# Graph attention: the mask added by GpSimd in SBUF in seven of sixteen steps of a layer

## The diff under test

In steps 1, 3, 5, 7, 9, 11 and 13 of each of the two layers the identity product is left out. After VectorE has written the argument, GpSimd adds the mask to it in place, in SBUF, and ScalarE's exponential waits for that instead of for VectorE.

```diff
+POOL_MASKS = (1, 3, 5, 7, 9, 11, 13)
...
+            def add_masks(k, steps):
+                for u in steps:
+                    pool.wait_ge(S["arg_ready"], k * STEPS + u + 1)
+                    y = gy[:, u % YBUFS, :]
+                    pool.tensor_tensor(y, y, noedge_t[:, u % T, halves[u // T]], ALU.add).then_inc(S["gmask_ready"], 1)
+
             pool.wait_ge(S["less_one"], 2)
             cut_keys(0)
+            add_masks(0, POOL_MASKS)
             deviations(0, 1)
             pool.wait_ge(S["rstd_ready"], norms[0])
             cut_keys(1)
+            add_masks(1, POOL_MASKS)
...
                 for u in range(STEPS):
-                    act.wait_ge(S["arg_ready"], k * STEPS + u + 1)
+                    if u in POOL_MASKS:
+                        act.wait_ge(S["gmask_ready"], k * len(POOL_MASKS) + POOL_MASKS.index(u) + 1)
+                    else:
+                        act.wait_ge(S["arg_ready"], k * STEPS + u + 1)
...
-                    mm(psum[:, b, :], identb_s[:], noedge_t[:, t, halves[half]], start=True, stop=False)
+                    if u not in POOL_MASKS:
+                        mm(psum[:, b, :], identb_s[:], noedge_t[:, t, halves[half]], start=True, stop=False)
...
-                    mm(psum[:, b, :], left_rows[:, t * P:(t + 1) * P], right_rows[:, half, :], start=False, stop=True
+                    mm(psum[:, b, :], left_rows[:, t * P:(t + 1) * P], right_rows[:, half, :], start=(u in POOL_MASKS), stop=True
```

More of the change, by code:

```diff
@@ L199, in build @@
                  "wh_psum wh_ready f2_ready f1_psum f1_ready fcol_saved alone_ready alone_saved "
-                 "small less_one top_ready top_psum toprow_ready key_link keyparts_ready keys_psum keyrow_ready gscore_ready arg_ready gprob_ready "
+                 "small less_one top_ready top_psum toprow_ready key_link keyparts_ready keys_psum keyrow_ready gscore_ready arg_ready gmask_ready gprob_ready "
                  "gpv_step gout_ready elu_out result_ready mask_in gfold_ready").split()
```

## The computation

```python
def gat(h, adj, W, a):              # h = relu(layernorm(x)), 1024 x 128
    Wh = h @ W
    f1, f2 = Wh @ a[:128, 0], Wh @ a[128:, 0]
    e = leaky_relu(f1[:, None] + f2[None, :], negative_slope=0.2)
    scores = where(adj > 0, e, -9e15)
    return softmax(scores, axis=1) @ Wh
x = x + elu(gat(h, adj, L2_W, L2_a) * nodemask[:, None])
x = x + relu(gat(h, adj, L3_W, L3_a))
```

## Baseline

| | |
|---|---|
| two runs | 317.0 and 337.51 us, median 327.26 |
| profiled execution | 318.11 us; span of its slowest core 316.3 us, of the others 311.8 to 314.2 |
| TensorE busy | 295.5 us, 93% of the span |
| VectorE busy | 204.6 us, 65% |
| ScalarE busy | 146.2 us, 46% |
| GpSimd busy | 69.1 us, 22% |
| the sixteen steps | 248.0 to 272.2 us in the first layer, 287.8 to 312.1 in the second |

### One profiled run, no edit

How to read it: one execution, slowest core, us unless ns; L and a number is a source line. 1 busy time by engine, 2 the same in 40 slices (tenths; PEclk the granted TensorE clock), 3 DMA queues, 4 the chain that set the end, 5 groups by cost and what they waited for, 6 DMA issues and landing times.

```text
span 316.3 us, 4353 instructions; the slowest of 8 cores (311.8 to 316.3 us)
## 1 busy us (share of the span) xinstructions
PE 295.5 (93%) x1529; PEld 138.9 (44%) x1529; DVE 204.6 (65%) x469; ACT 146.2 (46%) x270; POOL 69.1 (22%) x65
## 2 busy tenths in 40 slices
PE   8987899999998999999999999999998799988994
PEld 3433344445223333434343443432354378653784
DVE  3785607347476789877777779730045988859882
ACT  1406326153444755464646455567622446315450
POOL 2103999993125700000000002000004000120000
PEclk9999999999799999999999999999999999999998
DMA  6999700000014501101000100000000000000000
GB/s 151 312 307 335 237 0 0 0 2 1 0 44 106 126 3 25 28 0 24 4 24 5 28 0 3 0 1 2 1 3 0 0 2 0 0 2 1 0 35 33
DMA packets 6934, 14.59 MB, mean 46 GB/s; under 512 B 1920, under 2 KB 3584, under 8 KB 6912
## 3 DMA queue, kind: packets, MB, share of 16 engines
q1 hardware_dynamic: 6144, 12.73, 13.5%
q0 software_dynamic: 768, 1.57, 2.2%
HBM read 10.58 MB, written 0.52 MB: 35 GB/s over the span
## 4 chain that ended last, share of the span: by engine, by line
PE 76%; DVE 9%; DMA 5%; ACT 4%; SPq 2%; issue 2%; POOL 0%; DVEq 0%
PE banks L1123 9%; PE banks L1302 9%; PE banks L1109 9%; PE banks L1110 8%; PE banks L1047 8%; DMA k_rows<-in_adj 5%; PE banks L953 4%; DVE junk L642 3%; PE banks L1033 2%; PE banks L1058 2%; PE banks L1201 2%; PE banks L963 2%; PE banks L907 2%; PE banks L1270 2%; SPq L302 2%
## 5 line engine op out<-in xcount | busy, mean ns | idle before, releaser
L561 DVE CUSTOM_DVE_ANT_0 junk<-banks,noedge 128x1024 bf16<-128x1024 f32 x64 | 77.5, 1224 | 23.0 <-PE banks L1047 17.9
L833 ACT ACTIVATE work<-banks 128x512 f32<-128x512 f32 x128 | 69.2, 595 | 45.0 <-PE banks L1110 44.9
L1109 PE MATMUL banks<-noedge_t,identb_s 128*128 128x512 bf16 x128 | 48.8, 381 | 0.0
L1110 PE MATMUL banks<-q_rows,k_rows 99*128 99x512 bf16 x128 | 48.6, 380 | 0.0
L335 POOL TENSOR_TENSOR rstd<-var,minus_half 128x4 f32<-128x4 f32 x8 | 8.2, 1030 | 164.4 <-DVE var L455 164.4
L1302 PEld LDWEIGHTS banks<-wh,work 128*128 128x128 f32 x256 | 31.7, 191 | 5.9 <-ACT work L888 2.1
L1123 PE MATMUL banks<-work,vp 128*32 128x512 f32 x256 | 34.0, 604 | 0.0
L1302 PE MATMUL banks<-wh,work 128*128 128x129 f32 x256 | 33.2, 278 | 0.4
L1047 PE MATMUL banks<-k_rows,q_rows 96*128 96x512 bf16 x112 | 33.1, 379 | 0.4 <-DVE rowmax L561 0.3
L888 ACT ACTIVATE work<-work 128x512 f32<-128x512 f32 x32 | 19.9, 629 | 19.7 <-DVE work L670 16.5
L670 DVE SCALAR_TENSOR_TENSOR work<-qp,fcol,banks 128x512 f32<-128x512 f32 x32 | 23.1, 744 | 5.2 <-PE banks L1270 4.9
(11 more groups left out here) (163 smaller groups left out, 391.1 us busy)
## 6 DMA issues: line engine op xcount, KB each, us to landing
stage<-in_adj SPq DMA_DIRECT2D x4, 512.0 KB, 11.4
k_rows<-in_adj SPq DMA_DIRECT2D x4, 512.0 KB, 13.7
stage<-in_adj_t SPq DMA_DIRECT2D x4, 512.0 KB, 12.9
k_rows<-in_adj_t SPq DMA_DIRECT2D x4, 512.0 KB, 13.8
q_rows<-qp SPq DMA_DIRECT2D x48, 32.0 KB, 2.0
k_rows<-kp POOLq DMA_DIRECT2D x24, 64.0 KB, 2.8
late_s<-in_late_pack SPq DMA_DIRECT2D x1, 600.0 KB, 15.3
gru_s<-in_gru_pack SPq DMA_DIRECT2D x1, 579.0 KB, 7.8
```

Of the source, the lines that this page charges most:

```text
L561: v.tensor_tensor_reduce(junk[:, n % 2, :], two_banks(bank), noedge[:, t, :], 1.0, LOWEST, ALU.add, ALU.max, rowmax[:, b, at:at + 1]).then ...
L833: a.activation(work[:, n % PROBS, :], psum[:, 4 + n % 3, :], ACT.Exp, scale=HD ** -0.5).then_inc(S["prob_ready"], 1)
L1109: mm(psum[:, 4 + n % 3, :], identb_s[:], noedge_t[:, kt, c], start=True, stop=False)
L1110: mm(psum[:, 4 + n % 3, :], k_rows[0:ROWS + PARTS, head, kt * P:(kt + 1) * P], q_rows[0:ROWS + PARTS, head, c], start=False, stop=True).th ...
```

## Measured

The edit cost 1.4% of the run time.

The kernel with the change takes 1.0145 times as long as before (95% interval 1.0104 to 1.0185), about 4.6 us more: 321.2 to 322.8 us where the kernel before took 317.0 to 317.9 us. (The medians of all executions, 341.54 us against 337.36 us, are higher, because in many of them, of either kernel, one die ran at a lower clock; all ratios here leave those out.) The profiled execution took 323.31 us, the span of its slowest core is 321.5 us.

What follows compares the result with a forecast made beforehand. Bounds alternate: VectorE's arguments and each step's chain in the first eight steps, TensorE in the second. 2 x (1.2 - 0.64) = +1.1 us on 317.0, plus a little for VectorE held up: 318.3 us, range 316.2 to 321.5.

Steps and rivals of the forecast that it cites:

- Its product starts about 1.2 us later: First half of each layer: GpSimd's pass delays step five's product with the states about 1.2 us, and everything behind it.
- the delays of steps 1 and 3: First half of each layer: the pass's delays in these steps are mostly swallowed by VectorE's own lag.
- The estimate with the handover: GpSimd's pass between argument and exponential, handover included: 1.4 us, between 1.1 and 1.9.
- give nothing: Steps 1, 3, 5, 7 of each layer: leaving out four identity products saves nothing, since TensorE waits there anyway.
- 3 x 0.21 = 0.64 us saved per layer: Steps 9, 11, 13, where TensorE is the limit: leaving out three identity products saves 0.64 us per layer.
- In the second half scores run four steps ahead, which hides it: Second eight steps of each layer: scores issued four steps ahead hide GpSimd's pass, so no delay was counted.
- The rival that the passes and VectorE hold each other up: Experiments' rival, no chance given: GpSimd and VectorE delay each other reaching SBUF; loss goes by number of passes.

## Review

### Why the prediction was wrong

The prediction said 318.3 us, +1.1 us, with 0.55 us for each of the two layers; measured was +4.6 us (ratio 1.0145; 1.0132 in a repetition), outside its range. Its direction was right, its size wasn't. It missed two terms, the late step 15 of the first layer (+1.6 us) and TensorE's clock (about +2 us on the slowest core).

- **The main cause of the outcome.** GpSimd's pass in step 13 of the first layer holds back ScalarE's exponential of that step. ELU's exponential stands behind it in ScalarE's order, VectorE's sum and the argument of step 15 stand behind that, and TensorE stands still ahead of the next stage, whereupon its clock falls on most cores. With only ELU's exponential moved ahead of step 13's and every pass still there, the kernel took 318.36 us; the changed kernel beside it took 321.1 us and the kernel before 317.25 us. So about 2.8 of some 4.2 us are gone (ratios 1.0042 and 1.0132). At full clock 1.44 us of them show, from the first argument to the last reciprocal; the rest goes with the falls of the clock between the layers, which seven cores had and none has then. What remains, about 1.3 us, is the pass itself: 2 x 1.17 us of delay in the first halves and 0.1 us of step 15, still a little late, less 1.1 us that the left-out identity products give back.
- **The sum as measured.** On the slowest core of the two profiles the way from the first argument to the last reciprocal grew from 62.86 to 67.81 us. Of the 4.95 us, 2.3 are the delay of the two first halves, 1.6 the late step 15, 2.1 the two falls of the clock, and 1.1 are saved.
- **"Its product starts about 1.2 us later" (the delay of step five): right.** It was 1.17 us in both layers, and the delays of steps 1 and 3 were indeed swallowed: the argument of step five starts 0.13 us later. The pass takes 1.15 to 1.16 us undisturbed; from the end of that argument to the start of its exponential it is 1.26 us, where it was 0.03. The estimate with the handover was 1.4, and how 1.4 us of pass become 1.2 us of delay the prediction doesn't say, so that the closeness of this term is in part luck. This rests on the trace. Beside it, the Trainium skill (GPSIMD Engine Reference, section 3.1, elementwise cycle accounting) gives about 2.6 cycles per element for an add of two tensors, which at its 1.2 GHz would be an estimate of 1.11 us for 512 elements; the trace agrees within 5%.
- **The four identity products of each first half "give nothing": right beside the passes.** With the passes and all identity products kept, the first halves took the same 12.34 us up to the argument of step 8. With the products left out and no passes they gave 0.19 us per layer.
- **"3 x 0.21 = 0.64 us saved per layer" (0.63 by its own factors): right in the second layer, 0.65 us.** In the first it was 0.43 us up to the argument of step 14, and the rest vanished behind the late step 15. With the seven products left out and no pass in their place the kernel took 315.37 us, a ratio of 0.9948, so the saving itself is real and small.
- **"In the second half scores run four steps ahead, which hides it": the step that failed.** It hides the pass from TensorE's products of that half, where 0.43 us were saved up to the argument of step 14, but not from what else stands in ScalarE's order. In the first layer ELU's exponential for the first half of the queries follows the exponential of step 13. It came at 269.44 instead of 267.00 us; VectorE's sum that needs it stands ahead of the argument of step 15, which came 3.00 us after that of step 14 instead of 1.39. The prediction put this at nothing, and it is 1.6 us. With passes in steps 9, 11 and 13 alone the kernel was no faster, 1.0026 (1.0003 to 1.0048): at full clock 1.6 us were lost against 1.1 us saved.
- **The clock: no term of the sum.** With step 15 late, TensorE stands still for 1.17 us ahead of the transposes of the next layer norm, and 0.8 to 2.7 us behind that its clock falls to 1.2 GHz for some us: 1.0 us per core on the way to the second layer. In the four profiles with a late step 15 (two of the changed kernel, one with the passes of the second half alone, one with the identity products kept) this happened on 6, 7, 3 and 3 of eight cores, in those of the four others (the kernel before, passes in the first half alone, no passes, ELU's exponential early) on none of 32. It isn't the number of products: with all identity products kept and the passes added it happened on three cores, with the products left out and no passes on none. Why some cores of an execution fall and others, with the same standstill, don't, no run shows. The slowest core sets the time, so few cores are enough.
- **What stays open.** In the first half of the second layer the clock fell too, at 1.0 to 1.3 us a time: on six and two cores in the two profiles of the changed kernel, and on one with the exponential moved. All nine falls began 0.1 to 0.4 us behind a standstill of TensorE of 1.57 us, ahead of the products of step 1, whose exponential waits for GpSimd; the kernel before has none there. So the delay of step 1, swallowed by VectorE, wasn't free for the clock. But the same standstill left the clock full in the first layer and on all cores of the kernel with only the passes of the first half, so it isn't enough by itself; where the identity products were kept it was 1.35 us, and no core fell. What else it takes was not isolated.
- **The rival that the passes and VectorE hold each other up** is worth tenths. Where VectorE's sum with both inputs in SBUF overlapped the pass of step 13, the pass took 1.54 us instead of 1.16, which is about 0.4 of the 1.6 us by which step 15 is late; in the kernel with the exponential moved such a sum took 0.99 us instead of 0.69. That every other pass kept its 1.15 to 1.17 us leaves no more to it. The Trainium skill (SBUF — State Buffer, section "Who interferes with whom") states that a VectorE instruction with two SBUF inputs contends with a GpSimd instruction that reads SBUF; the trace agrees. The arguments themselves have one input in PSUM and stayed at 744 ns; by the same section an instruction with at most one SBUF input, outside the two-port modes, doesn't contend.

### What to carry to other kernels

When a step of a chain moves to a slower engine, look at more than the consumer of its result: list what stands behind that consumer in the order of its engine, and who waits for that; an instruction that has long been ready may have to be moved ahead. Take the largest gain first, here 1.5 us for leaving the work out altogether, and set against it the latency of the new engine in every stage that runs only two steps ahead. And look whether a new wait makes TensorE stand still, even for one us, ahead of a stage that depends on its clock: even a delay that something else swallows can do so.

### What was not expected of the hardware

- GpSimd's pass over 128x512 float32 with two tensor inputs (the second bf16) takes 1.15 us, less than its pass with one tensor input and a constant over the same shape, 1.50 to 1.51 us in every trace.
- TensorE's clock fell after standstills of 1.17 and 1.57 us in stages in which TensorE was otherwise mostly busy, on some cores and not on others of the same execution, and a fall cost 0.9 to 1.3 us, once 2.2 us.
- A fall of the clock on any core counts: in the four profiles with a late step 15 the longest core loses more than the median one; in the changed kernel, from the first argument of the first layer to the last reciprocal of the second, it took 67.96 us on the longest core, 67.27 us in the median and 65.66 us at full clock.
